# Batched expert weights in a routed low-rank stage, with the next stage's first key and value projections made at its end

### What does this kernel compute?

```python
x = x + tanh(g_xattn[0]) * windowed_attention(layernorm(x), ctx)
x = x + tanh(g_ffn[0])   * routed_lora(layernorm(x))
x = x + tanh(g_xattn[1]) * rotary_attention(layernorm(x), ctx, ctx)
x = x + tanh(g_ffn[1])   * dequantised_mlp(layernorm(x))

def routed_lora(x):                       # E, R = 8, 16; TOP_K = 2
    logits = xf @ W_router.T
    probs = softmax(logits)
    topk_p, topk_i = top_k(probs, TOP_K)
    topk_p = topk_p / sum(topk_p)
    w = sum(one_hot(topk_i, 8) * topk_p[..., None], axis=1)
    h = einsum('td,erd->ter', xf, lora_A)
    lora_out = einsum('ter,eor,te->to', h, lora_B, w) * 2.0
    return x @ W_base.T + b_base + lora_out

def rotary_attention(query, key, value):  # 32 query heads, 8 key/value heads, d = 128
    q, k, v = rope(query @ wq), rope(key @ wk), value @ wv
    return softmax(q @ k.T / sqrt(128) + mask) @ v @ wo
```

### What does the change do?

The expert weights of four tiles are widened by one VectorE instruction, turned by four transposes into one PSUM bank, and multiplied with the hidden rows of four tiles by one VectorE instruction. TensorE's order in the stage is written out tile by tile; six tiles instead of five are normalised inside it. The key and value projections of the first half of the context are made by TensorE at the stage's end, into banks that the rotary stage reads; the weight pieces and context pieces they need come in another order on ScalarE and GpSimd. The rotary table is loaded at the start of the low-rank stage with a semaphore of its own, and the mask is waited for after the first rotations. In the rotary stage the key projection of the second half moves from the first attention step to a place before the first scores.

```diff
 EARLY = 5
+LORA_ROWS = 6
 DOWN_ROW = 32
...
                 g[name] = sbuf(first, name, [P, DC, TOK], F32R)
+            g["cs"] = sbuf(first, "cs", [P, 2, C])
+            for name in ("proj_done", "vproj_done", "rope_landed"):
...
-        wx = sb("wx", [P, 2, ER])
-        hwT = sb("hwT", [P, 2, P])
+        wx = sb("wx", [P, NT, ER])
+        hwT = sb("hwT", [P, TOK])
         c_raw = sb("c_raw", [P, C_RING, HALF])
         ch, cl = g["ch"], g["cl"]
...
         SMALL = (2, 3)
-        LG, WX, OUT = 4, 5, (6, 7, 0, 1, 4)
+        LG, WX, OUT = 4, 5, (0, 1, 6, 7, 4)
         XT2 = SMALL
...
         def _(sp):
             cT = a["ctxT"].rearrange("(c p) t -> p c t", p=P)
+            sp.dma_start(g["cs"][:, :, :], a["rope"].rearrange("p (a t) -> p a t", a=2)).then_inc(g["rope_landed"], 16)
...
             low_context(1)
             pool.wait_ge(gb_ready, 1)
-            pool.wait_ge(wx_ready, 1)
+            pool.wait_ge(wx_ready, NHALF)
             bias_added(0)
             bias_added(1)
-            for i in range(2, NT):
+            low_context(2)
+            bias_added(2)
+            low_context(3)
+            bias_added(3)
+            scale_of_rows(0)
+            low_piece(pool, g, 0, 0, Q23)
+            scale_of_rows(1)
+            bias_added(4)
+            bias_added(5)
+            low_piece(pool, g, 0, 0, WV)
+            scale_of_rows(2)
+            bias_added(6)
+            scale_of_rows(3)
+            bias_added(7)
+            for i in range(4, NT):
                 low_context(i)
-                bias_added(i)
-                if i - 2 < EARLY:
-                    scale_of_rows(i - 2)
-            low_piece(pool, g, 0, 0, Q23)
-            low_piece(pool, g, 0, 0, WV)
+                scale_of_rows(i)
             pool.wait_ge(g["tables_stored"], 33)
-            for i in range(EARLY, NT):
-                scale_of_rows(i)
 
         @block.scalar
...
             act.activation(gb[:, :], bb[:, :], ACT.Copy, scale=gate[:, 2:3]).then_inc(gb_ready, 1)
-            for u in range(NHALF, DC * NHALF):
+            for u in range(NHALF, 6):
                 high_context(u)
-            for i in range(EARLY):
-                if i < 2:
-                    high_piece(act, g, 0, 0, (Q23, WV)[i])
+            high_piece(act, g, 0, 0, Q23)
+            high_piece(act, g, 0, 0, WV)
+            for u in range(6, DC * NHALF):
+                high_context(u)
+            for i in range(LORA_ROWS):
                 act.wait_ge(out_done, i + 1)
...
-
-                if i >= 2:
-                    dve.wait_ge(wxT_done, i - 1)
-                dve.tensor_scalar(wx[:, i % 2, :].rearrange("p (e r) -> p e r", e=NE),
-                                  wa[:, i, :].unsqueeze(2).broadcast_to([P, NE, RANK]), LORA_SCALE, None, ALU.mult)\
+            for h in range(NHALF):
+                tiles = slice(h * TPH, (h + 1) * TPH)
+                dve.tensor_scalar(wx[:, tiles, :].rearrange("p i (e r) -> p i e r", e=NE),
+                                  wa[:, tiles, :].unsqueeze(3).broadcast_to([P, TPH, NE, RANK]), LORA_SCALE, None, ALU.mult)\
                    .then_inc(wx_ready, 1)
 
-            widen(0)
-            dve.wait_ge(small_ready, 2 * NHALF)
-            for i in range(NT + 1):
-                if i + 1 < NT:
-                    widen(i + 1)
-                if i < NT:
-                    dve.wait_ge(wxT_done, i + 1)
-                    if i >= 2:
-                        dve.wait_ge(out_done, i - 1)
-                    dve.tensor_tensor(hwT[:, i % 2, :], ps[:, WX, 0:P], hT[:, i * P:(i + 1) * P], ALU.mult)\
-                       .then_inc(hw_ready, 1)
-                if i >= 1:
-                    j = i - 1
-                    dve.wait_ge(out_done, i)
-                    dve.wait_ge(xb_ready, i)
-                    dve.scalar_tensor_tensor(x[:, j, :], ps[:, OUT[j % 5], :], gate[:, 2:3], x[:, j, :], ALU.mult, ALU.add)\
-                       .then_inc(x_ready, 1)
-                    dve.wait_ge(x_ready, i)
-                    dve.bn_stats(g["stats"][:, j, :], x[:, j, :]).then_inc(sums_done, 1)
-                    dve.wait_ge(sums_done, i)
-                    dve.bn_aggr(g["mv"][:, j, :], g["stats"][:, j, :]).then_inc(aggr_done, 1)
-                    dve.wait_ge(aggr_done, i)
-                    dve.tensor_scalar(g["veps"][:, j:j + 1], g["mv"][:, j, 1:2], EPS, None, ALU.add).then_inc(var_ready, 1)
-                if 0 <= i - 2 < EARLY:
-                    dve.wait_ge(rstd_ready, i - 1)
-                    norm_rows(dve, g, n2, xn, i - 2)
-                if 0 <= i - 4 < EARLY:
-                    norm_low(dve, g, n2, XT2, i - 4)
+            def weighted_hidden(h):
+
+                dve.wait_ge(wxT_done, h + 1)
+                dve.wait_ge(small_ready, NHALF + h + 1)
+                t = slice(h * HALF, (h + 1) * HALF)
+                dve.tensor_tensor(hwT[:, t], ps[:, WX, :], hT[:, t], ALU.mult).then_inc(hw_ready, 1)
+
+            def add(j):
+
+                dve.wait_ge(out_done, j + 1)
+                dve.wait_ge(xb_ready, j + 1)
+                dve.scalar_tensor_tensor(x[:, j, :], ps[:, OUT[j % 5], :], gate[:, 2:3], x[:, j, :], ALU.mult, ALU.add)\
+                   .then_inc(x_ready, 1)
+                dve.wait_ge(x_ready, j + 1)
+                dve.bn_stats(g["stats"][:, j, :], x[:, j, :]).then_inc(sums_done, 1)
+                dve.wait_ge(sums_done, j + 1)
+                dve.bn_aggr(g["mv"][:, j, :], g["stats"][:, j, :]).then_inc(aggr_done, 1)
+                dve.wait_ge(aggr_done, j + 1)
+                dve.tensor_scalar(g["veps"][:, j:j + 1], g["mv"][:, j, 1:2], EPS, None, ALU.add).then_inc(var_ready, 1)
+
+            weighted_hidden(0)
+            for i in range(NT):
+                add(i)
+                if 0 <= i - 1 < LORA_ROWS:
+                    dve.wait_ge(rstd_ready, i)
+                    norm_rows(dve, g, n2, xn, i - 1)
+                if 0 <= i - 3 < LORA_ROWS:
+                    norm_low(dve, g, n2, XT2, i - 3)
+                if i == 1:
+                    weighted_hidden(1)
+            norm_low(dve, g, n2, XT2, LORA_ROWS - 1)
...
                              lambda c: (wbh[:, c, :], wbl[:, c, :]), DC, final=False)
 
+            def weights_turned(h):
+
+                pe.wait_ge(wx_ready, h + 1)
+                if h >= 1:
+                    pe.wait_ge(hw_ready, h)
+                for j in range(TPH):
+                    last = pe.transpose(ps[:, WX, j * P:(j + 1) * P], wx[:, h * TPH + j, :], ident[:, :])
+                last.then_inc(wxT_done, 1)
+
             def experts(i):
-                pe.wait_ge(wx_ready, i + 1)
-                if i >= 1:
-                    pe.wait_ge(hw_ready, i)
-                pe.transpose(ps[:, WX, 0:P], wx[:, i % 2, :], ident[:, :]).then_inc(wxT_done, 1)
-                if i >= 1 and i + 3 < NT:
-                    base(i + 3)
-                pe.wait_ge(hw_ready, i + 1)
-                pe.matmul(ps[:, OUT[i % 5], :], hwT[:, i % 2, :], lb[:, :], start=False, stop=True).then_inc(out_done, 1)
+                pe.wait_ge(hw_ready, i // TPH + 1)
+                pe.matmul(ps[:, OUT[i % 5], :], hwT[:, i * P:(i + 1) * P], lb[:, :], start=False, stop=True).then_inc(out_done, 1)
+
+            def rows_turned(i):
+                norm_turn(pe, g, n2, xn, XT2, i)
 
             pe.wait_ge(wl_ready, 2)
             for i in range(4):
                 base(i)
-            for i in range(NT):
-                experts(i)
-                if i == 3:
-                    pe.wait_ge(small_ready, 2 * NHALF)
-                if 0 <= i - 3 < EARLY:
-                    norm_turn(pe, g, n2, xn, XT2, i - 3)
+            weights_turned(0)
+            base(4)
+            experts(0)
+            experts(1)
+            base(5)
+            weights_turned(1)
+            experts(2)
+            experts(3)
+            pe.wait_ge(small_ready, 2 * NHALF)
+            rows_turned(0)
+            base(6)
+            experts(4)
+            experts(5)
+            rows_turned(1)
+            base(7)
+            rows_turned(2)
+            experts(6)
+            experts(7)
+            rows_turned(3)
+            rows_turned(4)
+            pe.wait_ge(cl_ready, DC)
+            pe.wait_ge(x_ready, 6)
+            project_context(pe, g, 0, ps[:, KV_BANKS[0], :], 0, WK).then_inc(g["proj_done"], 1)
+            rows_turned(5)
+            project_context(pe, g, 1, ps[:, KV_BANKS[1], :], 0, WV).then_inc(g["vproj_done"], 1)
+
+
+KV_BANKS = (0, 4)
+
+
+def project_context(pe, g, which, dst, h, piece):
+
+    t = slice(h * HALF, (h + 1) * HALF)
+    pe.wait_ge(g["low_ready"], piece + 1)
+    return three_passes(pe, dst, lambda k: (g["wkvh"][:, which, k, :], g["wkvl"][:, which, k, :]),
+                        lambda k: (g["ch"][:, k, t], g["cl"][:, k, t]), DC)
...
         ch, cl = g["ch"], g["cl"]
-        cs = sb("cs", [P, 2, C])
+        cs = g["cs"]
 
...
         @block.sync
         def _(sp):
```

(55 more changed lines are left out.)

### What did one profiled run look like?

The page is one execution under the profiler, slowest core; times in us unless marked ns, Lnnn a source line. Parts: engine busy times, 40 slices in busy tenths (PEclk is TensorE's granted clock), DMA queues, the critical chain, the costliest instruction groups (busy, mean ns, idle before and its releaser), DMA issues. The chain is left out here.

```text
span 1093.0 us, 13751 instructions
## 1 busy us (share of the span) xinstructions
PE 1015.4 (93%) x4712; PEld 732.9 (67%) x4712; DVE 693.7 (63%) x1107; ACT 425.8 (39%) x1226; POOL 549.6 (50%) x396
## 2 busy tenths in 40 slices
PE   5688888879779999999999999999999979999998
PEld 1344443446467777777777777777777757888787
DVE  4899998878855776666667677765555552222223
ACT  3233333223214555455555454454534541212121
POOL 3566666545727667657766678653441120313021
PEclk9899999889888999999999999999999998999999
DMA  8000000002122434334433444420101005120002
GB/s 276 1 1 1 0 1 1 1 22 71 38 54 96 131 114 136 91 98 137 139 97 105 147 164 143 131 91 30 44 25 38 1 1 162 40 57 15 1 1 77
DMA packets 60964, 75.93 MB, mean 69 GB/s; under 512 B 8444, under 2 KB 44068, under 8 KB 60888
## 3 DMA queue, kind: packets, MB, share of 16 engines
q1 hardware_dynamic: 56032, 57.66, 16.7%
q0 software_dynamic: 4144, 17.04, 5.1%
q10 hardware_dynamic: 720, 0.36, 0.1%
HBM read 64.37 MB, written 10.68 MB: 69 GB/s over the span
## 5 line engine op out<-in xcount | busy, mean ns | idle before, releaser
L798 PE MATMUL ps<-xh,wqh 128*128 128x512 f32 (+1 forms) x432 | 176.2, 408 | 6.6 <-PEq L1289 5.1
L800 PE MATMUL ps<-xh,wql 128*128 128x512 f32 (+1 forms) x432 | 170.2, 394 | 0.0
L799 PE MATMUL ps<-xl,wqh 128*128 128x512 f32 (+1 forms) x432 | 169.2, 392 | 0.0
L1431 POOL TENSOR_TENSOR shared<-shared 128x512 f32<-128x512 f32 x64 | 87.7, 1370 | 143.2 <-DVE shared L1592 142.5
L1507 ACT ACTIVATE c_xn<-c_xn,c_mn 128x64 f32<-128x64 f32 x256 | 85.9, 337 | 90.8 <-DVE c_mn L1606 90.8
L798 PE MATMUL ps<-woh,oh 128*128 128x512 f32 x256 | 103.4, 404 | 4.3 <-DVE ol L1618 4.3
L1590 DVE TENSOR_TENSOR shared<-ps,cs 128x512 f32<-128x512 f32 x80 | 55.3, 691 | 79.7 <-PE ps L800 75.1
L398 POOL TENSOR_TENSOR r<-r 128x1024 f32<-128x1024 f32 x32 | 76.2, 2380 | 53.7 <-DVE r L610 53.6
L798 PEld LDWEIGHTS ps<-xh,wqh 128*128 128x128 f32 (+1 forms) x432 | 81.2, 188 | 31.7 <-issue 14.8
L799 PE MATMUL ps<-wol,oh 128*128 128x512 f32 x256 | 101.5, 396 | 0.0
L800 PE MATMUL ps<-woh,ol 128*128 128x512 f32 x256 | 101.3, 396 | 0.0
(11 more groups left out here) (182 smaller groups left out, 2174.0 us busy)
## 6 DMA issues: line engine op xcount, KB each, us to landing
stage<-in_wq SPq DMA_DIRECT2D x16, 512.0 KB
stage<-in_wo SPq DMA_DIRECT2D x16, 512.0 KB
w_wide<-dq SPq DMA_DIRECT2D x32, 172.0 KB, 2.7
stage<-w_wide SPq DMA_DIRECT2D x20, 256.0 KB, 3.0
qraw<-in_gate_qweight SPq DMA_DIRECT2D x16, 172.0 KB
qraw<-in_up_qweight SPq DMA_DIRECT2D x16, 172.0 KB
qraw<-in_down_qweight SPq DMA_DIRECT2D x10, 256.0 KB
w_down<-dq SPq DMA_DIRECT2D x10, 256.0 KB, 2.5
```

The source lines that it names most:

```text
L798: pe.matmul(dst, lh, rh, start=(first and c == 0), stop=False)
L799: pe.matmul(dst, lh, rl, start=False, stop=False)
L800: last = pe.matmul(dst, ll, rh, start=False, stop=(final and c == chunks - 1))
L1431: pool.tensor_tensor(qT[:, h * TPH:(h + 1) * TPH, :, p - 1, :], turn(ra), turn(rb), ALU.add)\
```

### How long did it take before?

| | |
|---|---|
| measured runs | 1097.34, 1097.15, 1096.70 us; median 1097.15 |
| profiled execution | 1095.16 us, span 1093.0 us, mean granted clock 0.969 |
| PE (TensorE matmul) busy | 1015.4 us, 93% |
| DVE (VectorE) busy | 693.7 us, 63% |
| ACT (ScalarE) busy | 425.8 us, 39% |
| POOL (GpSimd) busy | 549.6 us, 50% |

### Did it help?

Run time went down by 1.6%.

The changed kernel took 1078.05 us (median of four runs, 1076.22 to 1079.85) against 1096.93 us (median of four, 1092.75 to 1097.34) of the kernel before: ratio 0.9842, 95% interval 0.9823 to 0.9862. The profiled spans are 1075.9 and 1093.0 us.

What follows compares the result with a forecast made beforehand. TensorE was taken to set the time. The rotary start saves 15.5 us (18.2 against 33.7), the low-rank end about 1, less about 3 held back: net about 14 us less, 1083 us, between 1076 and 1092, chance 0.94 faster.

Steps and rivals of the forecast that it cites:

- TensorE's string of waits: TensorE's hand-over from low-rank to rotary stage: short waits between about 292 and 336 us; savings there last to the end.
- The sum of the parts that remain there: From stage boundary to the query projection at 335.66: projections, turns, last rotation and scores, 18.2 us against 33.7.
- the query projections and turns: In the rotary start: four query projections, 10.9 us, and turns, estimated at 1.5 from three of about 0.5.
- the wait for the last rotation: In the rotary start: VectorE's last rotation, three instructions of 0.69 us, counted as 2.1 us.
- The words beside the sum: In the rotary start: the wait for the last rotation is filled with the second key projection, 2.7 us.
- 3 us held back for half-clock work and a thinner first attention step: Set against the saving: about 3 us for a half-clock start behind remaining gaps and thinner filling in the first attention step.
- the end of the low-rank stage: Low-rank tail, VectorE-bound at its end: should end about 1 us earlier; VectorE loses six small widenings.
- The rival for slower: GpSimd's late context pieces delay VectorE's row normalisation; low-rank stage over 10 us later, half-clock rotary start, about 1101 us; slower 0.03.

### Why was the prediction right, and which of its terms were off?

- **Direction and mechanism held.** The forecast was that TensorE's string of waits between the low-rank and the rotary stage shrinks and that what is saved there stays to the end: 1083 us, within 1076 to 1092. The kernel took 1078.05 us, with 17.0 us saved between the first transpose of the expert weights and the first attention query projection (65.56 to 48.57 us) and an unchanged rest (757.34 and 757.36 us).
- **Main cause.** TensorE's idle tail in the low-rank stage and its gaps at the start of the rotary stage were filled with work that had stood behind them. For the same matmuls idle time fell from 14.10 to 4.46 us, and, as the clock no longer fell to half, busy time from 51.46 to 44.11 us (granted clock 0.84 to 1.00). The full gain takes both large parts: with the key and value projections put back to the rotary start alone, the kernel took 1085.4 us; with the expert weights handled tile by tile again alone, 1084.0 us; with both undone, 1089.6 us.
- **The rotary start was sized nearly right.** The sum of the parts that remain there was 18.2 us against 33.7 before; it measured 19.04. Most of the difference lies in the query projections and turns, 13.2 us instead of the 12.4 summed; the wait for the last rotation was 2.19 us against 2.1, the second key projection 2.86 against 2.7, the scores 0.80 against 1.0. The words beside the sum were less exact: the second key projection was to fill the wait for the last rotation. It stands behind that wait, since the rotation frees its bank, and fills GpSimd's sum of 1.50 us that follows. With that projection put back behind the first scores, a wait of 3.83 us returned and the kernel took 1081.2 us.
- **The term that failed: 3 us held back for half-clock work and a thinner first attention step.** Neither came. The clock was granted in full (1.00) through the whole stretch, in which the longest wait left is 2.19 us, and the first attention step kept pace: the stretch behind the first attention query projection is as long as before.
- **The other term that was too small: the end of the low-rank stage, put at about 1 us earlier.** It came 2.3 us earlier (31.85 to 29.53 us behind the first transpose), although one more tile is normalised in the stage and two projections are made in it. Batching cut VectorE's busy time in that tail from 27.84 to 23.96 us, and the boundary by 2.9 us, between two kernels that differ in it alone (both with the projections at the rotary start).
- **Not priced at all: the wait for the mask.** The prediction's sum has no wait ahead of the first rotation, and so no price for the change that removes it. With the rotation waiting for the mask again the kernel took 1086.5 us, 8.4 us more: 4.75 us of idle TensorE and 2.77 us of half clock in the trace. In the kernel before, that wait had lain beside a key projection at half clock and ended just after it; the projection made early exposes it.
- **The rival for slower did not occur.** GpSimd's late context pieces were to hold up row normalisation, and the low-rank stage was to end over 10 us later. GpSimd kept pace: ahead of its last three row scales it idled 0.80 to 0.83 us for VectorE. Single normalisations in the stage took up to 1.54 us instead of 0.55, but one of the kernel before had taken 1.81, and the stage ended earlier.

Not separated by a run: the 6.9 us by which the kernel with both large parts undone still beats the one before in this stretch (65.56 against 58.67). About 3.3 us of it were measured for the second key projection; the rest goes with the new order at the rotary start, with two leftover tiles instead of three. The traces show a wait of 2.35 us ahead of a row turn in the kernel before, and none there but 0.25 us ahead of another transpose with both parts undone; which of the moves removed it was not measured.

### What carries over to other kernels?

Batching small operations and moving work into an idle tail can each look modest alone and be worth more together, when the first ends an engine's serial steps early enough for the second to run beside another engine's tail. In the traces here they were worth 3.15 and 2.32 us alone and 10.10 together; by the medians of the executions 4.2, 5.6 and 11.6 us, so that the surplus is less sure than the sum. When work is made ready earlier, look for what its consumer also waits for: a load that was hidden before may be the next limit. Price a gap on TensorE by its length and by the clock of what follows it.

### What did the runs show of the hardware?

Gaps cost twice: once for their length and once for the clock behind them. With the first rotation waiting for the mask, sixteen matmuls behind a wait of 5.17 us ran at a granted clock of 0.50 for 6.02 us. Shorter waits in a row did the same: with the projections back at the rotary start, waits of 1.59, 2.24 and 2.08 us followed each other with only a row turn of four matmuls between them; the turn behind the second took 1.08 us instead of 0.60, and the key projection behind the third 5.25 us instead of 2.8. Matmuls of 512 columns then start 0.43 us apart instead of 0.23, at the lower of the two clock levels, 1.2 and 2.4 GHz. The Trainium skill, "TensorE: Matmul & The Clock Gate", section "Wait — 56ns, not 53.3ns?", gives 426.7 and 215.7 ns from start to start of 512-column matmuls at the two levels; the first agrees, the second is a little shorter than measured here.

The same wait does not always have the same effect. Ahead of the second key projection TensorE waited 2.19 us in the changed kernel and ran on at full clock (1.00), and so it did in three kernels with a part put back. With the expert weights handled tile by tile and the projections early it waited 2.19 us too, behind query projections that had run at 1.00, and the next twelve matmuls had a granted clock of 0.62 and took 4.40 us. No row shows what tells the two apart, so this stays open.

The stages ahead of the change, in which no edit touched TensorE's programme, ended at places up to 4.9 us apart (first transpose between 267.39 and 272.25 us). Counted from that mark, three kernels with the same low-rank stage reached its end at 29.51, 29.53 and 29.53 us, and in all seven kernels the part behind the first attention query projection took 756.9 to 757.5 us. Places counted from a mark could so be compared to a few tenths of a microsecond, except where the clock differed; whole times could not.
